# A two-layer vision tower on one core: retention phase rewritten around row-tiled scores, three groups in flight, and all three phases in one block

## The chip, the cores and the metric

One core of a Trainium2 chip runs the whole program. The metric is the device time of one execution in microseconds (us). The kernel before was run three times: 885.79, 884.14 and 886.79 us, median 885.79. Times below are from one profiled execution of it, unless they are said to be medians.

## The reference, cut to what matters

```python
h = tok(x)                                   # (8,1024,29) @ W + positions -> (8,1024,128)
h = h + retention_block(layernorm(h))        # 8 heads of 16, decay gamma_h ** (t-s), causal
h = h + moe(layernorm(h))                    # 6 experts, best one per token, hidden 512, gelu
h = h + attention(layernorm(h))              # one head of 128, softmax over the query axis
h = h + moe_by_image(layernorm(h))           # 16 experts, one for each of the 8 images

# retention_block
scores = q @ k^T / 4 * decay                 # per head
out    = scores @ v
normed = group_norm(out) * gn_weight + gn_bias
return silu(x @ W_G + normed) @ W_O

# moe (first): probs = softmax(x @ w_gating); gate = p1 / (p1 + p2 + 1e-9)
#              out = gate * (gelu(layernorm(x) * gamma @ w1[e]) @ w2[e])
```

Everything is float32. Matmuls on which a discrete choice depends are made as three passes over a high and a low part in a rounded format (fp32r); the others are plain f32, which TensorE runs as two passes.

## The kernel before, in words

There are 8192 tokens, 64 tiles of 128. The work has three phases, each in an `nc.Block()` of its own, so that the engines meet at the end of each.

**Phase 1** (`phase1`, lines 174 to 948) goes over 16 groups of 4 tiles (512 tokens; two groups are one image). Every engine runs a hand-written order of steps by `pipeline` (line 112), a loop body of two groups with some unrolled steps ahead and behind. In step `u`, group `u+1` is embedded, normalized and projected (`nxt`), group `u` goes through retention (`cur`), group `u-1` through group norm, silu and W_O (`prv`), and group `u-2` through routing (`prv2`); its rows are sent to memory in the order of the experts by GpSimd one step later. The tile names: `xnT` the normalized input transposed, `qT`, `kT`, `gT` its projections, `h` the running result, `ps_*` PSUM banks.

For each chunk of 128 tokens, retention is done as follows:
- GpSimd spreads q over eight copies with one head each unmasked: `q_head` (line 399), 128x1024, and once per group `q_in` (line 405), q with its decay.
- TensorE makes all 8 heads' scores with two full-height matmuls of 512 columns (line 452), into two PSUM banks.
- VectorE multiplies them by the decay matrix into `prob` (line 771, twice 512 columns), scales k by its decay into `k_out` (line 761), masks the new state (line 753) and carries the state with its decay (line 787).
- TensorE multiplies `prob` by the values with eight matmuls on column tiles 32 wide (line 476), one for each head, adds the carried state (line 483), makes v (line 442), transposes k (line 445) and makes the new state (line 464).

The rest of a step: ScalarE copies out of PSUM (line 616), takes squares (line 660) and roots as exp(-0.5 ln) (lines 620, 622, 673, 675), normalizes with four `Identity` activations a group (line 628) and computes `Silu` (line 695), for which a table is loaded (line 686) and the ln/exp table is loaded back (line 719). TensorE averages the squares (line 521). VectorE applies the norm (lines 830, 833), makes statistics (lines 734, 739), and routes with max, index and one-hot (lines 853 to 906). GpSimd scales the rows to send (`xn3`, `send`: lines 419, 425) and issues four indirect DMAs per group (line 387), one for each tile. These take up the slots between the `q_head` of the next group.

After the last group VectorE writes the experts' ends and tile tables (lines 921 to 939) and the gates (941 to 948), and SP pads each expert's region in `xs_dram` with six DMAs (line 358).

**Phase 2** (`phase2`, line 956) runs 37 tiles of 256 sorted rows through their expert: SP loads `xe` (line 1009), TensorE transposes and multiplies (1057, 1073 to 1075, 1083), GpSimd scatters the result back to `yt_dram` (1047). At its end it prepares the weights of the last layers (1089 to 1165).

**Phase 3** (`phase3`, line 1169) reads `yt_dram` back (`back`, line 1253), adds the experts' result to `h` (1558 for image 0 on VectorE; 1280 and 1284 for the others on GpSimd), and does attention and the last expert layer for 8 images.

The order of an engine is that of its instructions: a wait holds all that stands behind it on that engine. The line in which GpSimd's slots are set is

```python
pool.wait_ge(S["proj_sb"], 3 * u + 1)                   # line 396: q of this group copied out
pool.wait_ge(S["score"], 8 * u + 2 * c - 2)             # line 398: q_head buffer free again
pool.tensor_tensor(q_head[c % 2][:, :, :], qT[g]..., head_mask..., ALU.mult)
```

and phase 2 begins on SP with waits for the scattered rows, the pads and the expert weights (lines 1001 to 1004).

## Time and profile before

| what | value |
|---|---|
| device time, median of 3 runs | 885.79 us (884.14 to 886.79) |
| the profiled execution's own time | 884.17 us |
| span in its profile | 882.4 us |
| busy, share of the span | PE 85%, weight loads 59%, DVE 70%, POOL 48%, ACT 47% |
| phase 1 | from the start to the last row number of group 15, at 410 us |
| hand-over to phase 2, first expert matmul | 427.3 us |
| hand-over to phase 3 | from the last scatter at 560 us to the first attention score at 588 us |
| mean granted clock of TensorE | 0.952 of full |

In the profile PE is TensorE, DVE VectorE, ACT ScalarE, POOL GpSimd, SP the queue that issues most DMAs. An instruction's time runs from its start to its end. Matmuls overlap, so what one costs is read from the start of the next. An f32 matmul appears as two (its two passes). A `[x <-Y]` behind an instruction tells how long its engine was idle before it and who released it.

### The profile page before, as it was taken

How to read it: one execution, taken by the hardware profiler on the slowest of the kernel's cores; microseconds unless marked ns; L12 is line 12 of the kernel's file. 1: busy time of each engine (PE TensorE's matmuls, PEld its weight loads, DVE VectorE, ACT ScalarE, POOL GpSimd, SP SyncE). 2: the span in 40 equal slices, each digit the busy share in tenths (PEclk: the TensorE clock that was granted, in tenths of full speed). 3: DMA queues.
4: the chain of work that ended last, by engine and by line, in shares of the span. 5: the costliest groups of instructions: out<-in, count | busy, mean ns of one | idle time of the engine just before them, and what ended most of it. 6: DMA issues, size and time to landing. Idle time of an engine off the chain costs nothing. (4 is left out here: it accounts for less than half of the span.)

```text
span 882.4 us, 15713 instructions
## 1 busy us (share of the span) xinstructions
PE 748.5 (85%) x4614; PEld 519.1 (59%) x4614; DVE 614.8 (70%) x1862; ACT 411.7 (47%) x885; POOL 420.4 (48%) x391
## 2 busy tenths in 40 slices
PE   2999888888998889871699999359999999999983
PEld 1555555555555555551699999236665665666652
DVE  1579999999999999864355554456767767758643
ACT  2355665566555555671344444134534444344432
POOL 2455666677666766654156666313325235133010
PEclk9999999999999999975799999759999999999996
DMA  7300000000000000001352222210010110000001
GB/s 200 77 7 4 17 12 15 15 15 15 15 15 15 14 7 11 13 19 61 84 149 81 77 73 71 69 48 25 0 48 1 48 46 3 25 11 14 25 0 48
DMA packets 53854, 32.94 MB, mean 37 GB/s; under 512 B 14484, under 2 KB 50440, under 8 KB 53672
## 3 DMA queue, kind: packets, MB, share of 16 engines
q1 hardware_dynamic: 48664, 22.86, 10.0%
q0 software_dynamic: 4416, 9.09, 3.1%
q8 instruction: 27, 0.44, 0.2%
q10 hardware_dynamic: 720, 0.33, 0.1%
q14 instruction: 27, 0.22, 0.1%
HBM read 17.53 MB, written 14.72 MB: 37 GB/s over the span
## 5 line engine op out<-in xcount | busy, mean ns | idle before, releaser
L399 POOL TENSOR_TENSOR q_head<-qT,head_mask 128x1024 f32<-128x1024 f32 x64 | 120.9, 1900 | 86.9 <-ACT qT L616 84.9
L1460 ACT ACTIVATE p_prob<-p_ps_s,p_top_n 128x1024 f32<-128x1024 f32 x64 | 71.4, 1116 | 148.9 <-PE p_ps_a L1345 86.0
L1345 PE MATMUL p_ps_a<-p_prob,p_xs 128*128 128x512 f32 x256 | 121.5, 597 | 13.6 <-DVE p_xs L1540 13.5
L452 PE MATMUL ps_s<-q_head,kT 128*128 128x512 f32 x256 | 120.9, 595 | 0.1
L1532 DVE TENSOR_REDUCE p_top_n<-p_ps_s 128x1 f32<-128x1024 f32 x64 | 77.8, 1216 | 37.6 <-PE p_ps_s L1335 37.6
L1047 POOL DMA_INDIRECT yt_dram<-y_sb,to x74 | 71.4, 966 | 55.8 <-DVE y_sb L1146 42.2
L771 DVE TENSOR_TENSOR prob<-ps_s,decay 128x512 f32<-128x512 f32 x128 | 82.4, 678 | 6.6 <-PE ps_s L452 6.1
L1290 POOL TENSOR_TENSOR p_xn<-h,p_rs 128x512 f32<-128x512 f32 x14 | 14.3, 1039 | 138.6 <-DVE p_nm L1553 138.6
L387 POOL DMA_INDIRECT xs_dram<-send,row_i x64 | 64.7, 1010 | 24.1 <-issue 12.9
L1345 PEld LDWEIGHTS p_ps_a<-p_prob,p_xs 128*128 128x128 f32 x256 | 45.0, 190 | 52.3 <-issue 43.9
L1083 PE MATMUL ps_y<-w,hid 128*128 x592 | 72.0, 275 | 0.0
L628 ACT ACTIVATE xn<-h,nm,r 128x128 f32 (+1 forms) x128 | 52.7, 482 | 38.4 <-DVE nm L745 38.2
L1333 PE MATMUL p_ps_s<-p_x_hi,p_k_hi 128*128 128x512 f32 x128 | 68.4, 534 | 2.0 <-DVE p_k_lo L1546 1.5
L1083 PEld LDWEIGHTS ps_y<-w,hid 128*128 128x128 f32 x592 | 69.3, 192 | 0.0
L452 PEld LDWEIGHTS ps_s<-q_head,kT 128*128 128x128 f32 x256 | 43.7, 191 | 31.1 <-issue 26.6
L1110 ACT ACTIVATE hid<-ps_h 128x1024 f32<-128x1024 f32 x37 | 37.9, 1024 | 42.1 <-PE ps_h L1075 42.1
L1335 PE MATMUL p_ps_s<-p_x_hi,p_k_lo 128*128 128x512 f32 x128 | 51.1, 399 | 0.0
L616 ACT ACTIVATE v_pad<-ps_j 128x128 f32<-128x128 f32 x64 | 17.1, 267 | 72.8 <-DVE k_out L761 72.8
L1334 PE MATMUL p_ps_s<-p_x_lo,p_k_hi 128*128 128x512 f32 x128 | 50.8, 397 | 0.0
L1146 DVE COPY y_sb<-ps_y 128x256 f32<-128x256 f32 x37 | 15.7, 424 | 50.2 <-PE ps_y L1083 50.2
L1073 PE MATMUL ps_h<-x_hi,w_hi 128*128 128x256 f32 x148 | 45.7, 309 | 0.7 <-DVE w_lo L1140 0.7
L1074 PE MATMUL ps_h<-x_lo,w_hi 128*128 128x256 f32 x148 | 42.5, 287 | 0.0
(237 smaller groups left out, 1784.5 us busy)
## 6 DMA issues: line engine op xcount, KB each, us to landing
xe<-xs_dram SPq DMA_DIRECT2D x37, 129.0 KB, 2.2
out<-p_o_sb SPq DMA_DIRECT2D x16, 256.0 KB, 2.4
back<-yt_dram SPq DMA_DIRECT2D x7, 512.0 KB, 4.4
w<-in_L_ffn_w SPq DMA_DIRECT2D x12, 256.0 KB, 5.4
yt_dram<-y_sb,to POOLq DMA_INDIRECT x74
xs_dram<-send,row_i POOLq DMA_INDIRECT x64, 2.4
we<-in_L_ffn_We SPq DMA_DIRECT2D x4, 256.0 KB, 3.3
be<-in_L_ffn_be SPq DMA_DIRECT2D x1, 1024.0 KB, 5.3
```

Source lines behind the costliest of these rows:

```text
L387: pool.indirect_dma_start(out=m.xs_dram, out_offset=bass.IndirectOffsetOnAxis(ap=row_i[o][:, c:c + 1], axis=0), in_=send[o][:, c, :], in_o ...
L399: pool.tensor_tensor(q_head[c % 2][:, :, :], qT[g][:, c * P:(c + 1) * P].unsqueeze(1).to_broadcast([P, H, P]), head_mask[:, :].unsqueeze(2 ...
L452: pe.matmul(ps_s[half][:, :], kT[g][:, c * P:(c + 1) * P], q_head[c % 2][:, 4 * half:4 * half + 4, :], start=True, stop=True).then_inc(S[" ...
L628: ins = act.activation(dst(t), src(t), ACT.Identity, scale=r[:, t:t + 1], bias=nm[:, t:t + 1])
L771: dve.tensor_tensor(prob[c % 2][:, 4 * half:4 * half + 4, :], ps_s[half][:, :].rearrange("p (a t) -> p a t", a=4), decay[:, 4 * half:4 * h ...
L1047: pool.indirect_dma_start(out=m.yt_dram, in_=y_sb[(j - 1) % NY][:, s, :], in_offset=None, out_offset=bass.IndirectOffsetOnAxis(ap=to[(j - ...
L1083: mm = pe.matmul(ps_y[o][:, s * P:(s + 1) * P], hid[o][:, k, s * P:(s + 1) * P], m.w2[:, bass.ds(off + k * P, P)], start=(k == 0), stop=(k ...
L1333: pe.matmul(s, k_hi[g][:, ks], hi, start=True, stop=False)
L1335: mm = pe.matmul(s, k_lo[g][:, ks], hi, start=False, stop=True)
L1345: mm = pe.matmul(half(ps_a, hf), xs[kt % 2][:, :], half(prob[kt % 2], hf), start=(kt == 0), stop=(kt == TPB - 1))
L1460: act.activation(prob[kt % 2][:, :], ps_s[kt % 2][:, :], ACT.Exp, bias=top_n[:, kt:kt + 1], accum_out=sum_s[:, kt:kt + 1]).then_inc(S["exp ...
L1532: dve.tensor_reduce(top_n[:, kt:kt + 1], ps_s[kt % 2][:, :], AXX, ALU.max, negate=True).then_inc(S["top"], 1)
```

## The change

Phase 1 is written anew, the phases become functions that return one program part per engine, and one block runs the three parts of each engine behind one another.

1. **Scores by row tiles.** Heads are taken in pairs on 32 rows of the array. ScalarE copies q out of PSUM three times with a mask as scale (even heads, odd heads, all): `q2`, `qf`. Each chunk's scores are four matmuls with 32 rows and 256 columns, into four PSUM banks. GpSimd's `q_head` and `q_in` are gone. There is one set of four score banks and no longer two halves in turn.
2. **Decay carried by values.** v is scaled by gamma^-(t+1) when it is copied (`v_scale`), one 512-column VectorE multiply per group, and the scores are multiplied by a 0/1 causal matrix, 1024 columns at once. k needs no decay: four transposes per group and one copy by ScalarE. The state is accumulated in PSUM (an extra matmul by the identity adds the old one) and scaled as it is copied. The position's factor drops out in the group norm through a scaled epsilon (`eps_scale`), which GpSimd adds to the squares.
3. **One table.** silu(x) = x * exp(-ln(1 + exp(-x))): three ScalarE passes in place of one and two table loads.
4. **Three groups in flight.** Group n+2 is embedded and normalized, n+1 projected, n in retention, n-1 in group norm, silu and W_O, n-2 in routing, and n-3 sent. The steps are fully unrolled, -2 to 18.
5. **Work moved to GpSimd:** `x_lo`, `sqe`, `t2`, `tc`, the normalization `xn` (two passes) and `act_T`; the product for `send` moves to ScalarE.
6. **Routing** from the unnormalized h (transposed directly), with one-hot by comparison and the row numbers summed in PSUM. The gates are computed in phase 2 ahead of its first tile.
7. **Hand-overs.** No block ends between the phases. Pads come from a constant in memory and are issued by SP and ScalarE, three each. Phase 3's first reads wait for the scattered rows alone. The first `w_hi`, `w_lo` of phase 2 (now scaled by gamma) are made before its first rows arrive. GpSimd's work on image 1 waits until image 0 is normalized.

```diff
-        pe.matmul(ps_s[half][:, :], kT[g][:, c * P:(c + 1) * P],
-                  q_head[c % 2][:, 4 * half:4 * half + 4, :], start=True, stop=True)
+        for p in range(PAIRS):
+            rows = slice(32 * p, 32 * p + 32)
+            mm = pe.matmul(ps_s[:, p, 0:2 * P], kk[g][rows, cs], q2[g][rows, :, cs], start=True, stop=True)
+        mm.then_inc(S["score"], 1)
...
-    dve.tensor_tensor(prob[c % 2][:, 4 * half:4 * half + 4, :], ps_s[half]..., decay[...], ALU.mult)
+    dve.tensor_tensor(prob[c % 2]..., ps_s[:, :, 0:2 * P], causal..., ALU.mult).then_inc(S["prob"], 1)
...
+    def carry(n, c):
+        if cc > 0:
+            pe.matmul(ps_j[:, 0:P], ident[:, :], state[cc % 2][:, :], start=True, stop=False)
+        pe.matmul(ps_j[:, 0:P], k_out[g][:, c, :], v_pad[g][:, c, :, 0:4:3, :], start=(cc == 0), stop=True)
```

TensorE's new order (`step(n)`; `need` is a wait that is left out for counts of zero or less):

```diff
+            if cur: scores(n, 0)
+            if nx2: xt(n + 2)
+            if nx1: query(n + 1)
+            if p1:  variance(n - 1)          # waits for sqe(n - 1)
+            if cur: pv(n, 0); carry(n, 0); scores(n, 1)
+            if p2:  turn_h(n - 2)
+            if nx1: gating(n + 1); keys(n + 1)
+            if nx2: h0(n + 2)                # waits for prob(n, 1): same PSUM banks as the scores
+            if cur: pv(n, 1); carry(n, 1); scores(n, 2)
+            if p2:  logits(n - 2)
+            if nx1: values(n + 1)
+            if cur: pv(n, 2); carry(n, 2); scores(n, 3)
+            if nx1: turn_k(n + 1)
+            if p2:  places(n - 2)
+            if nx2: turn_x(n + 2)
+            if p1:  project_out(n - 1)       # waits for act_T(n - 1)
+            if cur: pv(n, 3); carry(n, 3)
```

The orders of the other engines in one step, in words of the code:

```diff
+ vector:  h1(n-2), carried(n-1,3), masked(n,0), stats(n-2), carried(n,0), masked(n,1), h0 add(n+2),
+          t1(n-1), nm2(n-2), carried(n,1), stats(n+2), masked(n,2), nm1(n+2), route(n-2), v_pad(n+1),
+          carried(n,2), masked(n,3), rows(n-2)
+ scalar:  sq(n-1), cen(n-1), xT(n+2), q x3(n+1), lvar, rstd(n-1), lv2, lv3, r3, r2(n-2), hT(n-2),
+          g(n+1), k(n+1), e1, e2, sg(n-1), lv1, r1(n+2), k_out(n+1), x_hi, xnT(n+2), send x4(n-2)
+ gpsimd:  x_lo(n+1), sqe(n-1), token and 4 indirect DMAs(n-3), t2, tc(n-1), xn x2(n+2), act_T(n-1)
```

```diff
-        for phase in (phase1, phase2, phase3):
-            with ExitStack() as ph:
-                phase(nc, ctx, ph, m, t, cst, out)
+        with nc.Block() as block:
+            @block.sync
+            def _(sp):
+                for phase in (first, second, third):
+                    phase.sync(sp)
...
-            sp.wait_ge(m.s_experts, 16 * N_EXPERT)
+        sp.wait_ge(m.s_experts, 16 * N_EXPERT)
+        sp.wait_ge(m.s_tables, m.n_tables)
...
+            if u == 1:
+                pool.wait_ge(m.s_gates, 8)
+                pool.wait_ge(S["xn0"], 2)
```

## Rows read from the trace of the kernel before

**Rows 1.** Windows: busy us of PE, PEld, DVE, ACT, POOL, then granted clock, DMA share, GB/s.
```profile
200.00:300.00 100.00, 89.43 (x640) 54.04 (x638) 90.44 (x281) 59.73 (x138) 68.02 (x52) 1.00 0.06 14
...
382.00:388.00 6.00, 3.76 (x54) 2.77 (x52) 5.31 (x35) 1.67 (x5) 1.66 (x2) 0.93 0.00 0
388.00:394.00 6.00, 3.83 (x10) 2.25 (x11) 1.64 (x5) 5.28 (x13) 3.32 (x4) 0.50 0.13 44
```

**Rows 2.** Timeline, 200 to 226 us: start, duration, engine; VectorE, then ScalarE, then GpSimd.
```profile
201.09 0.18 DVE L893 TENSOR_TENSOR row_e<-ps_m,next_row 128x24 f32<-128x24 f32 x1 [1.04 <-PE ps_m L601]
...
207.44 1.64 DVE L787 SCALAR_TENSOR_TENSOR state<-state,state_decay,s_new 128x128 f32<-128x128 f32 x1
...
213.02 0.87 DVE L734 BATCH_NORM_STATS2 stat<-h 128x6 f32 x4 [0.16 <-DVE h L818]
...
224.43 0.18 DVE L893 TENSOR_TENSOR row_e<-ps_m,next_row 128x24 f32<-128x24 f32 x1 [1.07 <-PE ps_m L601]
...
217.95 1.65 ACT L628 ACTIVATE xn<-h,nm,r 128x128 f32 x4
...
207.01 1.90 POOL L399 TENSOR_TENSOR q_head<-qT,head_mask 128x1024 f32<-128x1024 f32 x1
```

**Rows 3.** Timeline of TensorE, same stretch; what one costs is the next one's start.
```profile
202.50 0.65 PE L476 MATMUL ps_r<-prob,v_pad 128*32 128x128 f32 x16
203.07 0.49 PE L483 MATMUL ps_r<-q_in,state 128*128 128x128 f32 x2
203.40 1.88 PE L452 MATMUL ps_s<-q_head,kT 128*128 128x512 f32 x4
205.11 1.02 PE L511 MATMUL ps_m<-w_tok,xT_sb 128*128 128x512 f32 x2
...
222.97 0.63 PE L574 MATMUL ps_j<-p1x_lo,p1w_hi 128*128 128x512 f32 x2
```

**Rows 4.** Groups by line and shape, 0 to 340 us: count, busy us, mean ns, idle before.
```profile
L771 DVE TENSOR_TENSOR prob<-ps_s,decay 128x512 f32<-128x512 f32 x112 | 72.0, 678 | 6.4 <-PE ps_s L452 6.1
...
L387 POOL DMA_INDIRECT xs_dram<-send,row_i x44 | 44.7, 1015 | 8.7 <-issue 8.6
...
L405 POOL TENSOR_TENSOR q_in<-qT,q_decay 128x512 f32<-128x512 f32 x14 | 17.7, 1265 | 0.0
...
L830 DVE SCALAR_TENSOR_TENSOR t<-cen,gn_w,rstd 128x512 f32<-128x512 f32 x13 | 9.6, 742 | 0.0
...
L660 ACT ACTIVATE sq<-ps_r 128x512 f32<-128x512 f32 x13 | 7.5, 578 | 0.7 <-PE ps_r L483 0.7
```

**Rows 5.** Timeline: first scores, last value matmuls of group 15, its row numbers.
```profile
25.41 1.98 PE L452 MATMUL ps_s<-q_head,kT 128*128 128x512 f32 x4
...
385.24 0.65 PE L476 MATMUL ps_r<-prob,v_pad 128*32 128x128 f32 x16
...
409.93 0.17 DVE L906 CAST row_i<-row_f 128x4 uint32<-128x4 f32 x1
```

**Rows 6.** Timeline of the hand-over from phase 1 to phase 2.
```profile
415.07 0.96 POOL L387 DMA_INDIRECT xs_dram<-send,row_i  x1 [0.30 <-issue]
...
422.66 3.82 SPq L1009 DMA_DIRECT2D xe<-xs_dram  x4
...
427.25 0.55 PE L1073 MATMUL ps_h<-x_hi,w_hi 128*128 128x256 f32 x1 [0.67 <-DVE w_lo L1140]
```

**Rows 7.** DMA issues: KB each, us from issue to landing.
```profile
xs_dram<-send,row_i POOLq DMA_INDIRECT x64, 2.4
```

**Rows 8.** Timeline of the hand-over from phase 2 to phase 3.
```profile
559.53 0.96 POOL L1047 DMA_INDIRECT yt_dram<-y_sb,to  x1 [0.31 <-issue]
...
566.84 0.93 SPq L1253 DMA_DIRECT2D back<-yt_dram  x2
...
569.69 1.14 DVE L1558 SCALAR_TENSOR_TENSOR h<-back,gate,h 128x128 f32<-128x128 f32 x4 [4.54 <-DMA back<-yt_dram]
...
574.60 3.23 DVE L1558 SCALAR_TENSOR_TENSOR h<-back,gate,h 128x128 f32<-128x128 f32 x4
```

More of the change, by code:

```diff
@@ new lines, in tower, with _ @@
+        with ExitStack() as ph:
+            m.w1 = ph.enter_context(nc.sbuf_tensor("w1", [P, E0 * HID], F32))
+            m.w2 = ph.enter_context(nc.sbuf_tensor("w2", [P, E0 * HID], F32))
+            with ExitStack() as ph1:
+                first = phase1(nc, ctx, ph1, m, t, cst, out)
+            with ExitStack() as ph2:
+                second = phase2(nc, ctx, ph2, m, t, cst, out)
+        with ExitStack() as ph3:
+            third = phase3(nc, ctx, ph3, m, t, cst, out)
+        with nc.Block() as block:
[3 more added lines that the diff above has]
+                    phase.sync(sp)
+            @block.gpsimd
+            def _(pool):
+                for phase in (first, second, third):
+                    phase.gpsimd(pool)
+            @block.tensor
+            def _(pe):
+                for phase in (first, second, third):
+                    phase.tensor(pe)
+            @block.scalar
+            def _(act):
+                for phase in (first, second, third):
+                    phase.scalar(act)
+            @block.vector
+            def _(dve):
+                for phase in (first, second, third):
+                    phase.vector(dve)
@@ L215, in phase1 @@
-    nm1, nm2 = (sb(f"nm{i}", [P, GT]) for i in (1, 2))
-    inv2 = sb("inv2", [P, GT])
-    v3 = sb("v3", [P, GT])
-    xn = sb("xn", [P, GT, P])
-    xnT = [sb(f"xnT{i}", [P, GN]) for i in (0, 1)]
-    x_hi, x_lo = (sb(n, [P, GN], F32R) for n in ("p1x_hi", "p1x_lo"))
-    w_hi = [sb(f"p1w_hi{i}", [P, P], F32R) for i in range(3)]
-    w_lo = [sb(f"p1w_lo{i}", [P, P], F32R) for i in range(3)]
-    qT = [sb(f"qT{i}", [P, GN]) for i in (0, 1)]
-    kT = [sb(f"kT{i}", [P, GN]) for i in (0, 1)]
-    gT = [sb(f"gT{i}", [P, GN]) for i in (0, 1)]
@@ L227, in phase1 @@
-    q_in = [sb(f"q_in{i}", [P, GT, P]) for i in (0, 1)]
-    q_head = [sb(f"q_head{i}", [P, H, P]) for i in (0, 1)]
-    k_out = [sb(f"k_out{i}", [P, P]) for i in (0, 1)]
-    v_pad = [sb(f"v_pad{i}", [P, H // 2, 4, DH]) for i in (0, 1)]
+    lv1, r1, nm1 = (sb(n, [P, GT]) for n in ("lv1", "r1", "nm1"))
+    lv2, r2, lv3, r3, nm2 = (sb(n, [P, GT]) for n in ("lv2", "r2", "lv3", "r3", "nm2"))
+    xn = sb("xn", [P, GT, P])
+    xnT = sb("xnT", [P, GN])
+    x_hi = sb("x_hi", [P, GN], F32R)
+    x_lo = sb("x_lo", [P, GN], F32R)
@@ L235, in phase1 @@
+    sqe = sb("sqe", [P, GN])
     cen = sb("cen", [P, GN])
[L236 removed]
     lvar = sb("lvar", [P, GN])
@@ L950, in need @@
-def need(eng, s, count):
-    if count > 0:
-        eng.wait_ge(s, count)
+    ps_s = psum("ps_s", [P, PAIRS, GN])
+    ps_j = psum("ps_j", [P, GN])
+    ps_r = psum("ps_r", [P, GN])
+    ps_m = [psum(f"ps_m{i}", [P, GN]) for i in (0, 1)]
+    names = ("setup_ps setup_sb w_parts wgate xt_ps xT h0_ps h0 st1 r1 nm1 xn xnT_ps x_hi xnT x_lo q_ps q k_ps k "
+             "g_ps g v_ps v_pad kT_ps k_out score prob pv st_ps state sq cen sqe var_ps rstd t1 t2 tc sig act_T "
+             "wo_ps h1 st2 r2 nm2 hT_ps hT lg_ps route pos_ps row send token").split()
```

2449 lines of the change are left out of this document (1235 added, 1214 removed).

## The prediction

> **What bounds the kernel now.** I read the windows first. In the steady part of phase 1 TensorE is busy 89 and VectorE 90 of 100 us, GpSimd 68, ScalarE 60, at the full clock (2.4 GHz) [rows 1]. Two engines are nearly full. The timeline gives the length of a step: routing of one group and of the next begin at 201.09 and 224.43, 23.34 us apart [rows 2]. Part of VectorE's time is no work: the state update took 1.64 us while GpSimd ran `q_head` from 207.01 to 208.91, and ended with it [rows 2]. On TensorE the two full-height score matmuls of a chunk cost 205.11 - 203.40 = 1.71 us, four times a step 6.8 us; the eight value matmuls on column tiles cost 0.57 us, the state's 0.33 [rows 3]. Phase 1 has a first scores start at 25.41, the last value matmuls at 385.24 and the last row numbers at 409.93 [rows 5]. The hand-overs come next: rows in flight until 418, first load 422.66, first matmul 427.25 [rows 6]; last scatter 559.53, first read 566.84, first use 569.69 [rows 8]. The inside of phases 2 and 3 is not touched, and I leave it as it is.
>
> **Work of a step, after.** Prices on TensorE: an f32 pass of 512 columns 0.43 us (four in 1.71), of 128 columns 0.11, an fp32r pass 0.23 (two in 0.63, one in about 0.40) [rows 3]. The scores as row tiles are not in the trace. Lower bound: the column tiles' 0.57 us [rows 3]; upper bound: no overlap, eight passes of 256 columns, 1.71 us. I take 0.9, nearer to the column tiles, but with four times their width to load as weights. Behind the column tiles the change of tiling is at most 0.1 us: 0.33 for two passes that cost 0.22 [rows 3].
>
> The Trainium skill (TensorEngine Tiling (Array Packing), Key Properties) says that a change of tiling mode drains TensorE, which speaks against eight more changes a step; by the row it is 8 x 0.1 us, which the 0.9 holds already. The skill's page TensorE: Matmul & The Clock Gate (Measured speedup vs the span model) gives 3.07 times for four row tiles; by that the scores would cost 0.56 us and the sum below would be some 11 us lower, an estimate that no run here has shown yet.
>
> So TensorE has 23.34 x 0.89 = 20.8 us now, loses 4 x 0.8 for scores and 0.6 for the embedding (also row-tiled), gains 0.9 for the identity matmuls of the state: about 17.9. VectorE: four masks of 1024 columns at 1.2 (two of 0.68, less one start) [rows 4], statistics twice 1.5 (0.87 for the first half of one [rows 2], 0.6 estimated for the rest), `h0`, `h1`, `v_pad`, `t1` 0.7 each, small operations 3: about 13.5. ScalarE: 14 copies or functions of 512 columns at about 0.5 in a row (0.58 alone [rows 4]), `send` 1.65 [rows 2], small ones 2: about 10.7, without its two table loads. GpSimd: six passes of 512 columns with two inputs at 1.1 to 1.27 [rows 4], four indirect DMAs at 1.0 [rows 4] plus 0.3 idle each [rows 6], `tc` 0.6 (one input; not in the trace, bounds 0.3 and 1.27, I take half), gaps: about 15. No engine is full at 18. What bounds is then the order.
>
> **The loop that sets the step.** Let 0 be the moment when GpSimd has `act_T(n-1)`. TensorE makes `project_out` (eight passes of 128, 0.9) and `pv(n,3)` (0.9), ready at 1.8. ScalarE comes later: it still has `x_hi`, `xnT` of group n+2, just transposed, and then `send` (1.65), so `sq(n)` runs 2.6 to 3.2. GpSimd `sqe` 1.27: 4.5. `variance` 0.86 and its way to the end: 5.4 (its root is off the path, ready before `t1`). Behind it on TensorE stand `pv(n+1,0)` 0.9, `carry` 0.4, `scores` 0.9, `turn_h` 0.5, `gating` and `keys` 0.7 each, `h0` 0.4: 9.9. On VectorE `t1(n)` is queued behind the `h0` addition: 0.7 and 0.74 [rows 4]: 11.35. GpSimd's scatter (token, four indirect DMAs, 5.6) runs from 4.6 to 10.2 beside that and just fits. Then `t2` 1.3 and `tc` 0.75: 13.4; `e1`, `e2`, `sg`, each waiting for the last, 0.6 each: 15.2; `lv1`, `r1`, queued behind them, 0.6: 15.8; `nm1` 0.2; the two `xn` passes 2.4: 18.4; `act_T` 1.4: **19.8 us a step**, where it was 23.34.
>
> The cost of the moved parts: every GpSimd pass that is new stands on this loop but `x_lo`; ScalarE's third q copy and the two table loads do not (they are beside TensorE's wait). `masked(n,3)` ends at about 19.9, level with `project_out`: VectorE is next in line if the loop gets shorter.
>
> **Start and end.** The first scores come later: group 1's embedding, statistics (1.5), root, two GpSimd passes (2.4) and transposes stand before `scores(0,0)` on TensorE, and `x_lo(0)` is on GpSimd. I get 31 us for 25.41 [rows 5]. Steps 0, 1, 2 lack stages: 13, 18.8 and 19.4; thirteen more at 19.8 make 308.6 in all. The last value matmuls then start at 31 + 308.6 - 1 = 338.6 for 385.24: -46.6. From there to the last row numbers, at the half clock (1.2 GHz) that the drain of the pipeline has now [rows 1]: pv 1.3, `sq` 0.6, `sqe` 1.3, the scatter of group 13 5.6 (with variance and root beside it), `t2` to `act_T` 5.2, W_O 2.1, `h1` 0.7, transposes, copy and logits 3.7, route 1.8, places and rows 1.6: 23.9, where it is 24.7 [rows 5]. Together -47.4.
>
> **Hand-overs.** The last scatter ends at 415.07 + 0.96 and lands 2.4 later [rows 6, 7], at 418.4; the load that waits for it starts at 422.66. Without the block's end the 4.3 go, and 0.6 more as `w_lo` is made early: -4.9. Pads by two queues and the gates (about 3 us on VectorE) are hidden by the 8 us of that scatter; without this cover they would cost 1 to 3. Into phase 3: 559.53 + 0.96 + 2.4 = 562.9 against 566.84 [rows 8]: -3.9; the weight preparation on VectorE ends at about 565 and stays hidden behind the read. The second half of image 0 took 3.23 us for the first half's 1.14 [rows 8], as GpSimd worked on image 1 beside it; that waits now: -2.1. What is late next is GpSimd's own image 1, wanted 15 us later. Sum -10.9.
>
> **Sum:** -47.4 - 10.9 = -58.3. The profiled execution took 884.17, 1.6 below the median, so it comes to 825.9, as a median to **827 us**.
>
> **Rivals.**
> *A shorter loop* (chance 0.2). If score tiles cost the 0.57 of the column tiles, both scores on the loop give 0.7 back, and if VectorE reaches `t1` before the scatter is over, GpSimd's own round decides: `sqe`, scatter, `t2`, `tc`, the sigmoid, root, `xn`, `act_T`, 18.2 us. That is 1.6 x 15 steps = 24 us less: 803. For it speaks that column tiles do overlap threefold; against it, that `t1` stands behind nine TensorE pieces.
> *Score tiles that don't run side by side* (0.13): 0.8 for each of two scores on the loop, 1.6 x 16 = 26: 853. It is also the case in which the change does not do what it says on TensorE. Against it speak the column tiles [rows 3].
> *GpSimd and VectorE in each other's way* (0.14). The row of 1.64 us shows VectorE held until GpSimd's pass was over [rows 2], and GpSimd gets seven such passes a step with `tc`. On the loop `t1` and `nm1` can be hit, and `route` ahead of `v_pad` and `masked(n,3)`: 1 to 1.3 us each time; at 1.5 us a step over 16 it is 24: 851. By my order GpSimd is scattering at `t1` and idle at `nm1`, so I count none. The Trainium skill (SBUF — State Buffer, SBUF: two separate sides) states it as an exclusive lock for a whole instruction, against VectorE instructions with two SBUF inputs; by that rule, the trace agrees.
> *The clock: slower than before* (0.05). Where TensorE had 3.83 of 6 us busy, the granted clock was 0.50, that is 1.2 GHz, and it had been 0.93 with 3.76 of 6 just before; at 89 of 100 it is 1.00 [rows 1]. After the change TensorE has about 17.9 of 19.8 us, with one wait of near 2 us before `pv(n,2)`. If the half level were granted in the steps, some 9 us of TensorE's pieces on the loop double: 29 us a step, +147 over 16 steps, about 974. From 40% of the steps at the half level on, the kernel is slower than before. The busy share speaks against it.
>
> **Chances.** The forecast 0.48 (own range 812 to 843, one us a step either way), the rivals 0.2, 0.13, 0.14 and 0.05. For eight in ten: from the shorter loop less half a us a step, 795, to the two dear cases and a few us, 860. About 0.3% (2.7 us) is what a measurement of this kernel can tell from no change. Faster 0.94: all but the clock and a sliver for no change; same 0.01; slower 0.05.
>
> **What would show it.** Right: steps of 19 to 20.5 us between two `next_row` copies; the score rows with starts of the next instruction 0.6 to 1.2 us later; GpSimd busy about 75% and its `t2` released by `t1`; ScalarE without table loads; first xe load within 1 us of the last scatter's landing; first scores near 31 us, row numbers of group 15 near 362. Wrong: `t2` released by GpSimd's own scatter (shorter loop); score pieces of 1.7 us; `t1`, `nm1` or `route` of 1.2 us and more; a granted clock under 1.00 between 60 and 330 us. More than 3 us of change inside phases 2 or 3 would also break the sum.

## The result and the profile after

The changed kernel takes 861.8 us in the median (859.7 to 863.4), the kernel before 885.2 on the same chip: a ratio of 0.973, 95% interval 0.971 to 0.976. It is 23 us faster; 58 were forecast. The profiled execution of it took 863.4 us with a span of 861.6, so the two spans to compare are 882.4 and 861.6: 20.8 us.

Where they went can be laid out along the marks of [rows 5, 6, 8]. These are the same marks in the timeline of the changed kernel:

```profile
30.14 1.02 PE L473 MATMUL p_ps_s<-p_q,p_kk 32*128 32x256 f32 x8 [0.26 <-DVE p_wgate L882]
...
374.16 1.08 PE L484 MATMUL p_ps_r<-p_prob,p_v_pad 128*32 128x128 f32 x16
...
400.39 0.18 DVE L813 TENSOR_REDUCE p_row_i<-p_row 128x4 uint32<-128x24 f32 x1
...
401.72 3.19 ACTq L290 DMA_DIRECT2D xs_dram<-const_pads  x3
...
405.19 1.07 POOL L365 DMA_INDIRECT xs_dram<-p_send,p_row_i  x1 [0.30 <-issue]
...
410.83 3.82 SPq L986 DMA_DIRECT2D xe<-xs_dram  x4
...
414.83 0.58 PE L1048 MATMUL ps_h<-x_hi,w_hi 128*128 128x256 f32 x1
...
547.18 0.95 POOL L1021 DMA_INDIRECT yt_dram<-y_sb,to  x1 [0.30 <-issue]
...
552.72 1.14 DVE L1574 SCALAR_TENSOR_TENSOR h<-back,gate,h 128x128 f32<-128x128 f32 x4
...
556.28 1.14 DVE L1574 SCALAR_TENSOR_TENSOR h<-back,gate,h 128x128 f32<-128x128 f32 x4
...
567.34 0.47 PE L1344 MATMUL p_ps_s<-p_x_hi,p_k_hi 128*128 128x512 f32 x1 [1.50 <-DVE p_k_lo L1561]
```

Phase 3's first attention scores in the timeline of the kernel before:

```profile
587.76 0.76 PE L1333 MATMUL p_ps_s<-p_x_hi,p_k_hi 128*128 128x512 f32 x1 [1.50 <-DVE p_k_lo L1546]
```

Stretch by stretch, in us (before, after, difference, forecast):

```
start to first scores                       25.4    30.1    +4.7    +5.6
first scores to last value matmuls         359.8   344.0   -15.8   -52.2
last value matmuls to last row numbers      24.7    26.2    +1.5    -0.8
last row numbers to first expert matmul     17.3    14.4    -2.9    -4.9
expert phase, to its last scatter's end    133.2   133.3    +0.1     0.0
last scatter to first attention scores      27.3    19.2    -8.1    -6.0
attention phase, with what lies around      294.6   294.3   -0.3     0.0
```

All but one line are within some 2 us of the forecast, the third with the other sign. The second one misses 36, and it is the sixteen steps of the first phase. A window over their steady part, with the columns of [rows 1]:

```profile
100.00:370.00 270.00, 228.72 (x2158) 162.96 (x2156) 157.12 (x456) 145.55 (x315) 156.51 (x142) 0.89 0.06 15
```

VectorE fell from 90% to 58%, as the work removed says. But TensorE is still busy 85% of the time, and its granted clock, 1.00 before, has a mean of 0.89: it spends part of each step at 1.2 GHz. The mean of twelve steady steps, from one `project_out` to the next, is 22.7 us, where 19.8 were forecast and 23.34 stood before.

One such step in the timeline of the changed kernel, all engines in order of time (start, duration, engine, and at the end of a line how long the engine had stood and for whom):

```profile
197.70 1.27 POOL L387 TENSOR_TENSOR p_act_T<-p_tc,p_sg 128x512 f32<-128x512 f32 x1
...
198.31 0.27 DVE L778 TENSOR_TENSOR p_state<-p_ps_j,p_state_scale 128x128 f32<-128x128 f32 x1
...
198.68 0.60 PE L559 MATMUL p_ps_j<-next_row,ident 128*128 128x30 f32 x2 [0.88 <-DVE oh L799]
...
200.15 1.91 PE L528 MATMUL p_ps_m<-p_wo,p_act_T 128*128 128x128 f32 x8
...
203.84 0.60 ACT L657 ACTIVATE p_sq<-p_ps_r 128x512 f32<-128x512 f32 x1 [0.84 <-PE p_ps_r L489]
...
207.90 0.71 PE L473 MATMUL p_ps_s<-p_q,p_kk 32*128 32x256 f32 x8
208.55 0.65 PE L539 MATMUL p_ps_j<-ident,h 128*128 128x128 f32 x4
...
211.70 0.68 DVE L840 TENSOR_TENSOR p_t<-p_cen,p_rstd 128x512 f32<-128x512 f32 x1
...
212.47 1.26 POOL L371 TENSOR_TENSOR p_t<-p_t,p_gT 128x512 f32<-128x512 f32 x1 [0.63 <-DVE p_t L840]
...
213.82 1.93 POOL L374 TENSOR_SCALAR p_tc<-p_t 128x512 f32<-128x512 f32 x1
...
215.78 0.63 ACT L707 ACTIVATE p_e<-p_tc 128x512 f32<-128x512 f32 x1 [4.56 <-POOL p_tc L374]
...
218.05 0.20 ACT L718 ACTIVATE p_r<-p_lv 128x4 f32<-128x4 f32 x1
218.29 0.16 DVE L854 SCALAR_TENSOR_TENSOR p_nm<-p_mv,p_r 128x4 f32<-128x4 f32 x1 [2.77 <-ACT p_r L718]
...
218.53 1.04 POOL L379 TENSOR_TENSOR p_xn<-h,p_r 128x512 f32<-128x512 f32 x1 [2.78 <-DVE p_nm L854]
218.58 0.18 DVE L791 TENSOR_TENSOR p_eq<-p_ps_j,p_top 128x24 f32<-128x24 f32 x1
218.79 0.82 DVE L794 TENSOR_TENSOR p_e<-p_eq,p_expert_up 128x24 f32<-128x24 f32 x1
...
218.81 0.80 PE L509 MATMUL p_ps_j<-p_state,ident 128*128 128x128 f32 x2 [2.18 <-DVE p_eq L791]
...
219.65 1.04 POOL L382 TENSOR_TENSOR p_xn<-p_xn,p_nm 128x512 f32<-128x512 f32 x1
219.86 0.87 DVE L799 TENSOR_TENSOR oh<-p_e,p_c 128x24 bf16<-128x24 f32 x1
219.96 1.24 PE L473 MATMUL p_ps_s<-p_q,p_kk 32*128 32x256 f32 x8
220.65 1.27 POOL L387 TENSOR_TENSOR p_act_T<-p_tc,p_sg 128x512 f32<-128x512 f32 x1
...
221.13 1.11 PE L459 MATMUL p_ps_m<-ident,p_kk 128*128 128x128 f32 x4
...
222.49 1.09 PE L418 MATMUL p_ps_m<-ident,p_xn 128*128 128x128 f32 x4
```

Three things are to be seen. `tc`, the clamp on GpSimd, takes 1.93 us; the forecast gave it 0.6. `act_T` is ready at 221.92, but the next `project_out` starts at 223.37, 1.45 us late: TensorE's `carry(n,2)` stood 2.18 us for `eq` of `route(n-2)`, since both use the bank `ps_j`, and VectorE had `route` queued behind `nm1`, which waits through ScalarE for the clamp. And behind that idle time the pieces cost double: `scores(n,3)` 1.17 us from start to start, where `scores(n,1)` costs 0.65; `project_out` (the one at 200.15) 1.84.

The clock in the step before, while it is low, in the step shown, and over the end of a step in which it stays up:

```profile
188.00:197.60 9.60, 6.94 (x84) 5.22 (x80) 6.08 (x20) 2.65 (x6) 5.56 (x5) 1.00 0.03 9
197.80:204.40 6.60, 5.72 (x46) 4.73 (x45) 2.90 (x7) 3.77 (x9) 2.45 (x2) 0.50 0.01 2
204.60:218.00 13.40, 11.45 (x118) 7.55 (x114) 7.98 (x24) 8.20 (x18) 8.50 (x8) 1.00 0.10 25
284.00:300.00 16.00, 11.43 (x120) 7.55 (x120) 9.21 (x26) 10.97 (x25) 8.89 (x10) 1.00 0.01 4
```

The steps are not all alike. The level falls in nine of the twelve steady steps, between 0.7 us before and 1.8 us after the start of `carry(n,2)`, and stays at 1.2 GHz for 6.8 us. In all nine it covers `project_out`, but only in three of them, the step shown among them, `scores(n,3)` too. In the other three steps it does not fall, and `project_out` takes 1.06 us.

There is a second wait on the same bank: before the row numbers' matmuls (`places`, at 198.68 for the step before) TensorE stood 0.88 us. The view names `oh`, but that had ended at 197.78; `places` also waits for `carried(n,2)`, the copy of the state that frees `ps_j`, and that ended at 198.58, queued behind `route` and `v_pad`. In nine of the twelve steps this wait is 0.4 to 0.9 us.

The waits in the clamp's chain and of `carry(n,2)` summed over the stretch 100 to 370 us (us in total, times, longest):

```profile
ACT p_e L707 <- POOL p_tc L374: 59.0, 13, 4.9
DVE p_nm L854 <- ACT p_r L718: 33.3, 11, 3.1
...
PE p_ps_j L509 <- DVE p_eq L791: 26.8, 11, 2.5
```

These gave three suspects, each to be taken away alone: the clamp's price, the order of `route` and `nm1`, and the lower clock.

### The profile page after: what moved, and what is told of

It is laid out like the page before. It is cut to its first block, busy times and chain, and to the rows that moved or that the text cites. A ratio compares the mean times of both kernels' runs of the same rounds, so it can differ in the third digit from the quotient of the medians.

```text
span 861.6 us, 15159 instructions
## 1 busy us (share of the span) xinstructions
PE 718.4 (83%) x5080; PEld 529.4 (61%) x5080; DVE 496.8 (58%) x1426; ACT 384.1 (45%) x788; POOL 378.8 (44%) x389
## 3 DMA queue, kind: packets, MB, share of 16 engines
HBM read 18.90 MB, written 14.72 MB: 39 GB/s over the span
## 4 chain that ended last, share of the span: by engine, by line
PE 48%; POOL 17%; issue 13%; DVE 12%; ACT 8%; DMA 1%; SPq 0%; POOLq 0%; DVEq 0%; ACTq 0%
PE p_ps_a L1356 9%; PE ps_y L1058 8%; POOL xs_dram L365 6%; POOL p_tc L374 4%; POOL p_t L371 2%; POOL p_sqe L350 2%; PE p_ps_m L528 2%; PE ps_h L1048 2%; PE ps_h L1049 2%; PE ps_h L1050 2%; DVE p_top_n L1547 2%; PE p_ps_s L1344 2%; PE p_ps_s L1346 2%; PE p_ps_s L1345 2%; PE p_ps_f L1421 2%
## 5 line engine op out<-in xcount | busy, mean ns | idle before, releaser
L1356 PE MATMUL p_ps_a<-p_prob,p_xs 128*128 128x512 f32 x256 | 123.2, 605 | 13.5 <-DVE p_xs L1555 13.4
L768 DVE TENSOR_TENSOR p_prob<-p_ps_s,p_causal 128x1024 f32<-128x1024 f32 x64 | 77.7, 1214 | 22.9 <-PE p_ps_s L473 22.9
L365 POOL DMA_INDIRECT xs_dram<-p_send,p_row_i x64 | 63.6, 994 | 34.8 <-issue 29.0
L484 PE MATMUL p_ps_r<-p_prob,p_v_pad 128*32 128x128 f32 x1024 | 46.0, 303 | 6.2 <-DVE p_prob L768 6.2
L473 PE MATMUL p_ps_s<-p_q,p_kk 32*128 32x256 f32 x512 | 48.3, 448 | 0.3 <-DVE p_wgate L882 0.3
L509 PE MATMUL p_ps_j<-p_state,ident 128*128 128x128 f32 x96 | 21.0, 302 | 29.2 <-DVE p_eq L791 29.2
L379 POOL TENSOR_TENSOR p_xn<-h,p_r 128x512 f32<-128x512 f32 x16 | 16.7, 1042 | 62.8 <-DVE p_nm L854 62.8
L707 ACT ACTIVATE p_e<-p_tc 128x512 f32<-128x512 f32 x16 | 10.1, 629 | 73.7 <-POOL p_tc L374 73.7
L484 PEld LDWEIGHTS p_ps_r<-p_prob,p_v_pad 128*32 128x32 f32 x1024 | 26.5, 117 | 26.7 <-issue 14.4
```

The source lines that it names most:

```text
L365: pool.indirect_dma_start(out=m.xs_dram, out_offset=bass.IndirectOffsetOnAxis(ap=row_i[o][:, c:c + 1], axis=0), in_=send[o][:, c, :], in_o ...
L484: mm = pe.matmul(ps_r[32 * pr:32 * pr + 32, c * P:(c + 1) * P], v_pad[g][:, c, pr, 2 * r:2 * r + 2, :], prob[c % 2][:, 2 * pr + r, :], sta ...
L768: dve.tensor_tensor(prob[c % 2][:, :, :].rearrange("p (a r) t -> p a (r t)", r=2), ps_s[:, :, 0:2 * P], causal[:, :, :].rearrange("p (a r) ...
L1356: mm = pe.matmul(half(ps_a, hf), xs[kt % 2][:, :], half(prob[kt % 2], hf), start=(kt == 0), stop=(kt == TPB - 1))
```

## The experiments

For each: median, ratio to the kernel before with its interval, mean of twelve steady steps (between starts of `project_out`, first phase), granted clock from 100 to 340 us.

```
                  us     ratio (95%)             step us   clock
changed kernel    861.8  0.973 (0.971 to 0.976)  22.7      0.87
e1_route_first    858.0  0.970 (0.966 to 0.975)  22.1      0.88
e2_no_clamp       814.2  0.922 (0.919 to 0.925)  19.5      0.98
e3_both           805.2  0.911 (0.908 to 0.913)  18.5      0.98
e4_fill           852.4  0.963 (0.960 to 0.966)  21.5      1.00
e5_order_fill     843.4  0.953 (0.951 to 0.956)  20.8      0.99
e6_clamp_vector   821.8  0.930 (0.928 to 0.932)  19.5      0.97
e7_scores_twice   866.2  0.981 (0.978 to 0.984)  22.8      0.93
e8_vector_early   800.8  0.905 (0.903 to 0.908)  18.4      0.97
e9_silu_table     814.0  0.921 (0.919 to 0.923)  19.5      0.98
e10_max_only      855.8  one run                 22.2      0.89
e11_silu_order    799.1  0.904 (0.903 to 0.906)  18.3      0.97
e12_silu_early    818.6  0.927 (0.925 to 0.929)  19.5      0.97
e13_silu_vector   794.5  0.899 (0.896 to 0.902)  18.1      0.96
e14_act_first     797.9  0.903 (0.900 to 0.906)  18.1      0.97
e15_early_twice   807.8  0.917 (0.914 to 0.919)  18.9      0.98
```

**The order of route and nm1.**

```diff
-            if nx2:   # nm1(n+2), ahead of route
-                dve.wait_ge(S["r1"], 2 * (n + 3))
-                dve.scalar_tensor_tensor(nm1 ...)
             if p2:
                 route(n - 2)
+            if nx2:   # nm1(n+2), behind route
+                dve.wait_ge(S["r1"], 2 * (n + 3))
+                dve.scalar_tensor_tensor(nm1 ...)
```

> Only the order of two pieces on VectorE: route(n-2) stands before nm1(n+2), which waits for ScalarE's r1 behind the three passes of the sigmoid. Everything is computed. Theory (a wait that the prediction passed over: TensorE's carry(n,2) stands 2.18 us for eq of route(n-2) in the shared bank, and project_out comes 1.45 us after act_T, through carry, scores, turn_k and turn_x at the lower clock): project_out starts at act_T's end, the step falls from 23.2 to about 21.8 us, the whole by about 20 us, to 840 (835 to 847). Rival (the wait is slack, and GpSimd's chain t2, tc, act_T alone sets the step; project_out would come as late for turn_x, which needs xn): no change, 858 to 864. Rival (the clock): the idle time only moves, to between turn_k and turn_x, and project_out still runs at the lower clock: 850 to 858.

858.0 us: 4 us, not 20. The intervals of the two ratios overlap (0.966 to 0.975, and 0.971 to 0.976), so in the whole time even the 4 us are not clear of noise; the mean step of the profile is 0.6 us shorter. The wait of `carry(n,2)` is gone, and the time is not. TensorE's timeline of e1 says where it is:

```profile
217.90 0.38 PE L559 MATMUL p_ps_j<-next_row,ident 128*128 128x30 f32 x2 [1.08 <-issue]
...
219.25 1.12 PE L418 MATMUL p_ps_m<-ident,p_xn 128*128 128x128 f32 x4 [0.87 <-POOL p_xn L382]
220.47 2.08 PE L528 MATMUL p_ps_m<-p_wo,p_act_T 128*128 128x128 f32 x8
```

TensorE does its pieces early at full clock and then stands 1.08 us before `places` (1.36 to 1.39 us in the other eleven steps) and 0.87 us before `turn_x`, for `xn`. The first of these is the shared bank again: `carried(n,2)`, which `places` waits for, is now queued behind `nm1` (it ends at 217.80). So the new order took one wait on `ps_j` away and made another longer. `project_out` now starts as soon as `act_T` allows, but at the lower clock, and takes 2.08 us. The third expectation (the idle time only moves) held, at its upper end; the time alone does not tell it from the second (858 to 864), the trace does.

**The clamp left out.**

```diff
-                pool.wait_ge(S["t2"], n)
-                need(pool, S["sig"], 3 * (n - 1))
-                pool.tensor_scalar(tc[:, :], t2[:, :], SILU_MIN, 3e38, ALU.max, ALU.min).then_inc(S["tc"], 1)
...
-                act.activation(e1[:, :], tc[:, :], ACT.Exp, scale=-1.0).then_inc(S["sig"], 1)
+                act.activation(e1[:, :], t2[:, :], ACT.Exp, scale=-1.0).then_inc(S["sig"], 1)
```

> Leaves out the clamp of the gated value at -44 (GpSimd's TENSOR_SCALAR tc, 1.93 us a step); e1 and act_T read t2. Theory (tc's size is the mis-sized term: 1.93 us where the prediction took 0.6): tc, e1, e2, sg, lv1, r1, nm1, xn and act_T all come 1.9 us earlier, the wait of carry(n,2) moves with nm1, so the step falls by 1.9 us to 21.3 us and the whole by 27 to 31 us, to 833 (829 to 838). Rival (another chain, TensorE's order or the scatter of GpSimd, is as long): less than 8 us, 854 or more.

814.2 us, 48 less, and 3.2 us a step: more than the operation itself takes, and far under the 829 to 838 that I expected. The clock went from 0.87 to 0.98 with it.

> e1 and e2 together (the clamp is left out). Theory (the two terms are in a row): the gains add, the step falls to 19.9 us, the whole to 812 (806 to 820). Rival (another loop lies close behind, TensorE's pieces or t1 behind h0 on VectorE): less than the sum, with the step at 20.5 us or more, 825 or more.

805.2 us, just under the range; step 18.5. Next to e2 the order of `route` is worth 0.9 us a step, where next to the changed kernel it was 0.6. In e2 TensorE stands 0.45 us before `carry(n,2)` and 0.87 us before `places`; in e3 both waits are gone, and 0.4 us before `turn_x` and 0.57 before `project_out` stand there instead.

**The clock alone.** In the time in which TensorE waits for `route`, it gets matmuls that nobody reads:

```diff
                 pv(n, 2)
+                if nx1:
+                    pe.wait_ge(S["k"], n + 2)
+                    for _ in range(8):
+                        pe.matmul(ps_m[1][:, :], w_hi[0][:, :], x_hi[:, :], start=True, stop=True)
                 carry(n, 2)
```

> Eight more matmuls of 512 columns (0.23 us each) into TensorE's free bank between pv(n,2) and carry(n,2), in the time in which it waits for route; their result is written over by turn_k and read by nobody. No wait goes. Theory (the half clock that follows the idle 2.18 us is a term by itself: carry, scores(n,3), turn_k and turn_x take about 1.4 us more than at full clock, and project_out 0.9 more): the granted clock goes from 0.89 to near 1.00 in the steady stretch, and the step falls by 1.4 to 2.3 us, the whole by 20 to 34 us, to 835 (828 to 842). Rival (the clock is a by-product: at act_T's end TensorE stands anyway): less than 6 us, 856 or more; slower than 864 if the filling pushes carry back.

852.4 us with more work for TensorE. The steady window of e4:

```profile
100.00:340.00 240.00, 211.99 (x2094) 148.52 (x2095) 147.80 (x429) 136.15 (x297) 147.60 (x135) 1.00 0.06 16
```

The clock is 1.00, and TensorE still stands 0.6 us for `eq` behind the filling, so the filling itself delays nothing there. The step falls by 1.2 us, a little less than the lower bound of what I expected; the whole gains 9 us, not 20 to 34. The steady steps account for 12 x 1.2 = 14; the first `project_out` comes 4.8 us later (69.25 for 64.5), as in the first steps the filling is not in idle time.

> e1_route_first, and six matmuls of 512 columns that nobody reads, in TensorE's idle time ahead of turn_x (written over by turn_x). Everything of the kernel is computed. e1 gave 4 us instead of 20: its TensorE stood 1.1 and 0.9 us before turn_x instead of 2.2 us before carry(n,2), and project_out took 2.08 us, the scores after it 1.24 at the lower clock. Theory (clock): with the idle time filled the granted clock is near 1.00, project_out takes 1.1 us, and the step falls from 22.9 to 21 us or less, the whole to 828 (820 to 834). Rival (no clock effect on the loop, GpSimd's chain ends when it ends): 852 to 860.

843.4 us, and 1.3 us a step less than e1: between theory and rival. With e4 it says that the lower clock costs 1.2 to 1.3 us of each step, and that the order of `route` is worth 0.7 at full clock.

**The clamp on VectorE** (the same operation between `stats(n+2)` and `masked(n,2)`, and `route` first):

> Everything is computed: the clamp is taken by VectorE, between its statistics of x(n+2) and masked(n,2), and route stands before nm1. Theory (it was GpSimd's price of this operation, 1.93 us, and not the operation): VectorE takes 0.4 to 0.7 us for it, of which some lies in its wait; the whole comes to 812 (806 to 820), close to the 805 without a clamp. Rival (VectorE is late in that stretch, masked(n,2) and nm1 move back by as much as GpSimd saved): 835 or more.

821.8 us, just outside what I expected. Its steps at full clock are 19.0 and 19.45 us by turns where those of e3, without a clamp, are 18.30 and 18.75: 0.7 us more, for an operation of 0.40. TensorE waits 0.5 us a step for `masked(n,2)`, which stands behind the clamp on VectorE, and 0.2 in e3. The groups of the clamp, by line and shape, in e6 on VectorE and in e10 on GpSimd (first fence e6, second e10):

```profile
L850 DVE TENSOR_SCALAR p_tc<-p_t 128x512 f32<-128x512 f32 x15 | 6.0, 399 | 1.6 <-POOL p_t L371 1.6
```

```profile
L374 POOL TENSOR_SCALAR p_tc<-p_t 128x512 f32<-128x512 f32 x13 | 19.4, 1490 | 1.1
```

VectorE needs 0.40 us where GpSimd needs 1.93.

**One operation instead of two.**

```diff
-                pool.tensor_scalar(tc[:, :], t2[:, :], SILU_MIN, 3e38, ALU.max, ALU.min).then_inc(S["tc"], 1)
+                pool.tensor_scalar(tc[:, :], t2[:, :], SILU_MIN, None, ALU.max).then_inc(S["tc"], 1)
```

> The changed kernel with the clamp on GpSimd as one operation (max) instead of two (max, min); the upper bound 3e38 never acts. Theory (its price of 1.93 us goes by the operations on each element): 1.3 us, and the whole falls by 10 us or more, to 850. Rival (the price is that of this instruction on GpSimd, whatever its operations): 1.93 us still, and 860 to 864.

1.49 us for 1.93, 0.5 us a step, 855.8 us in one run: between the two expectations. All sixteen clamps of the changed kernel took 1.91 to 1.93 us and all sixteen of e10 1.48 to 1.49, whatever ran beside them. One operation with one input still costs more than GpSimd's addition of two inputs in the same profile, 1.27.

**Is TensorE's work on the loop?** Each score matmul twice (`for p in 2 * list(range(PAIRS))`):

> Each score matmul of the changed kernel is issued twice into the same place (the second writes the same values), so TensorE has four more sets of row tiles a step, 0.65 us each at full clock. Theory (TensorE's pieces are partly on the loop: c=0 and c=1 stand between project_out and the variance or before rstd, c=2 beside it): about 1.3 of the 2.6 us a step, less what a fuller TensorE gets back in clock: the whole 875 (862 to 890). Rival (TensorE as the bound): 2.6 us a step or more, 903. Rival (its pieces are all beside GpSimd's chain): 858 to 866.

866.2 us. Four more sets of row tiles a step cost 0.1 us a step; a doubled set takes 1.08 us from start to start for 0.65, so 4 x 0.43 = 1.7 us of work were taken in. Part of it is paid back: the clock rose from 0.87 to 0.93. In e4 a rise by 0.13 was worth 1.2 us a step, so by an estimate the 0.06 are worth some 0.6, and some 0.7 of the 1.7 us do lie on the loop. The time is inside the theory's range and at the edge of the last rival's; the rival of TensorE as the bound (903) is out. TensorE was busy and not the bound.

**The single ACT table undone.** ScalarE's Silu makes `act_T` from `t2`, with a table load on each side; the clamp, `e1`, `e2`, `sg` and GpSimd's `act_T` go.

```diff
-                act.wait_ge(S["tc"], n)
-                act.activation(e1[:, :], tc[:, :], ACT.Exp, scale=-1.0).then_inc(S["sig"], 1)
-                act.activation(e2[:, :], e1[:, :], ACT.Ln, bias=one[:, 0:1]).then_inc(S["sig"], 1)
-                act.activation(sg[:, :], e2[:, :], ACT.Exp, scale=-1.0).then_inc(S["sig"], 1)
+                act.preload_act_table_set("silu_and_others")
+                act.wait_ge(S["t2"], n)
+                need(act, S["wo_ps"], n - 1)
+                act.activation(act_T[:, :], t2[:, :], ACT.Silu).then_inc(S["act_T"], 1)
+                act.preload_act_table_set(LN_EXP)
```

> Undoes one part of the change, the single ACT table: t2 goes through ScalarE's Silu straight to act_T, with a load of its table before and of the exp-ln table after, and the clamp, e1, e2, sg and GpSimd's act_T are gone. Theory (the way around the table costs more than the two loads): act_T comes 1.9 + 2.0 + 2.4 us earlier on its own chain, while r1, nm1 and xn come 1.9 us (the clamp) and 2.0 - 0.6 - 1.3 = 0.1 us earlier; project_out stands behind turn_x, so the step falls by about 2.5 to 3 us, as in e2: 812 (804 to 820). Rival (the loads of about 1.3 us stand in a row with the chain, as in the kernel before): 835 or more.

814.0 us, as expected, and the same as e2, which has the way around the table but no clamp. ScalarE in the timeline of e9:

```profile
207.99 1.28 ACT L701 ACT_TABLE_LOAD   x1
210.51 0.63 ACT L704 ACTIVATE p_act_T<-p_t 128x512 f32<-128x512 f32 x1 [1.24 <-POOL p_t L373]
211.15 1.28 ACT L705 ACT_TABLE_LOAD   x1
212.45 0.30 ACT L708 ACTIVATE p_lv<-p_mv,eps 128x4 f32<-128x4 f32 x1
```

The first load is over before `t2` arrives and costs nothing; the second is on the path. From the start of Silu to that of `lv1` it is 1.94 us; from `e1` to `lv1` in the changed kernel it is 1.96. So the single table, taken by itself, won nothing, and with the clamp that it needs it lost 3.2 us a step.

> e9_silu_table and e1_route_first together, everything computed. In e9 the wait of carry(n,2) for route was 0.45 us and the clock near full. Theory: route first takes that wait and the 0.8 us instructions of route that stand beside GpSimd's xn: step 18.7 us as in e3_both, 803 (798 to 810). Rival (the sequence through project_out behind turn_x sets it): 810 to 816.

799.1 us; as expected, with a step of 18.3.

**The chain shortened.** `t1`, `t2` and the clamp on VectorE ahead of `h0(n+2)`, `route` ahead of `nm1`:

```diff
+                dve.tensor_tensor(t1[:, :], cen[:, :], rstd[:, :], ALU.mult).then_inc(S["t1"], 1)
+                dve.wait_ge(S["t1"], n)
+                dve.wait_ge(S["g"], n)
+                dve.tensor_tensor(t2[:, :], t1[:, :], gT[(n - 1) % 3][:, :], ALU.add).then_inc(S["t2"], 1)
+                dve.wait_ge(S["t2"], n)
+                need(dve, S["act_T"], n - 1)
+                dve.tensor_scalar(tc[:, :], t2[:, :], SILU_MIN, 3e38, ALU.max, ALU.min).then_inc(S["tc"], 1)
             if nx2:
                 dve.wait_ge(S["h0_ps"], n + 3)
...
-                dve.tensor_tensor(t1[:, :], cen[:, :], rstd[:, :], ALU.mult).then_inc(S["t1"], 1)
```

> Everything is computed. t1, t2 and the clamp stand on VectorE ahead of h0 of the group n+2 (they waited behind it, and t2 behind GpSimd's four scatters), and route before nm1. Against e6_clamp_vector (822) t1 starts at masked(n,1)'s end instead of 1.8 us later, and t2 takes 0.7 us on VectorE instead of 1.26 on GpSimd; h0, and with it scores(n,2), comes 0.6 us later. Theory (the loop still goes through t1, t2, the sigmoid and xn, and TensorE has some 17 us of work a step): the step falls by 1.5 to 2 us, TensorE's idle time is short enough for full clock, 795 (788 to 805). Rival (xn's statistics, stats(n+2) behind h0, become the later branch, so nothing is won): 815 to 825.

800.8 us, inside. The step of 18.4 us is longer than what I expected, 17.5 to 18.

> e11 with t1 and t2 on VectorE ahead of h0, and with project_out ahead of turn_x on TensorE, which then no longer waits for xn. Everything is computed. Theory: act_T is there 3 us earlier, and the loop from act_T to act_T is shorter than TensorE's own work, so TensorE with its some 16.5 us at full clock becomes the bound: step 17.0 to 17.5 us, whole 780 (772 to 790). Rival (xn behind stats and the second table load is the later branch: lv1 cannot start before the load ends): 798 to 805.

818.6 us: a miss, 18 us slower than e8. VectorE's `t1` and `t2` were early and `act_T` too, but I had swapped `turn_x` and `project_out`:

```diff
+            if p1:
+                project_out(n - 1)
             if nx2:
                 turn_x(n + 2)
-            if p1:
-                project_out(n - 1)
```

In the timeline of e12 ScalarE has `x_hi` and `xnT` a microsecond later, then the four `send` passes, and only then `sq`; GpSimd's `sqe` and TensorE's `variance` wait:

```profile
202.00 1.28 POOL L345 TENSOR_TENSOR p_x_lo<-p_xnT,p_x_hi 128x512 fp32r<-128x512 f32 x1 [3.07 <-ACT p_xnT L640]
...
203.34 0.58 ACT L647 ACTIVATE p_sq<-p_ps_r 128x512 f32<-128x512 f32 x1
...
205.32 1.13 PE L508 MATMUL p_ps_m<-p_sqe,p_average 128*128 128x512 f32 x2 [1.49 <-POOL p_sqe L351]
```

> e12 with TensorE's old order (turn_x ahead of project_out); everything computed. In e12 project_out ahead of turn_x made x_hi, xnT and the four send passes of ScalarE a microsecond later, and sq with them, so variance waited 1.49 us for sqe. Theory (that one swap cost e12 its gain): step from 19.5 to 17.8 us, the whole 794 (788 to 802). Rival (t1 and t2 ahead of h0 are what hurts, by scores(n,2)): 810 or more.

794.5 us: the swap alone had cost 24 us, 1.4 a step. This has the lowest median of the versions that compute everything (its interval touches that of e14 below): 0.899 of the kernel before (0.896 to 0.902), 0.924 of the changed one (0.899 / 0.973).

> e8_vector_early with act_T ahead of xn on GpSimd (sg is there 3 us before nm1). Everything is computed. Theory (in e8 TensorE still stands 0.57 us before project_out for act_T, whose 1.27 us lie behind xn): step from 18.4 to 17.8 us, the whole 792 (788 to 798). Rival (the time goes into the wait for k_out or for sqe, as in e12): 799 to 803.

797.9 us and 18.1 us a step for 18.4: 0.3 us, half of the 0.57 that TensorE stood for `act_T`, at the upper end of the time expected. The ratio's interval touches that of e8, so the gain of 2 to 3 us is likely, not sure.

> e8_vector_early with each score matmul issued twice into the same place, as in e7. In the changed kernel 2.6 us of additional TensorE work a step cost 0.3. Theory (with the chain shortened TensorE is the bound, 16.2 of 18.1 us busy): the step grows by 2 us or more, the whole to 835 (825 to 845). Rival (another chain sets the step still): 801 to 812.

807.8 us: the theory fell. The steady window of e15:

```profile
100.00:340.00 240.00, 226.58 (x2556) 166.77 (x2555) 161.58 (x495) 154.32 (x331) 124.19 (x127) 0.98 0.07 18
```

TensorE is busy 94% at nearly full clock, and the step grew by only 0.5 us (18.39 to 18.90), about one of the four additions of 0.43 (1.08 - 0.65). So even at 18.4 us TensorE alone does not set the step: it had room for three of the four. That a chain through all engines sets it, with about one set of scores on it, is the reading that fits; it was not shown further. The forecast's ladder has one set in its sum; its rivals reckon with two.

## Why the prediction was wrong

**What held.** The bound was read rightly as an order and not an engine (e7, e15). The start (30.1 for 31) and the untouched phases came out, the drain (26.2 for 23.9) within 2.3 us; it has the same clamp in it, and from `t2` to `act_T` took 6.7 us for 5.2. That both hand-overs together agree (-11.0 for -10.9) is luck: one gave 2.0 less and the other 2.1 more. The row tiles run side by side: 0.65 us a set, from 207.90 to 208.55, at the low end of the bounds 0.57 to 1.71 and nearer to the prediction's other estimate, 0.56, than to the 0.9 that I took. The rival "score tiles that don't run side by side" is out. So is "a shorter loop": GpSimd stood 0.63 us for `t1` before `t2`, its scatter over. GpSimd was busy 58% of the time (156.51 of 270), not about 75%.

**The step that failed** is "the loop that sets the step", 19.8 us for 22.7. Three of its terms:

*`tc` 0.6 (bounds 0.3 and 1.27).* The mechanism was right and the size was not: 1.93 us, outside the bounds. I had bounded a GpSimd pass with one input from above by its passes with two, 1.27. With that price the ladder's `tc` step of 0.75 is some 2.0, 1.3 us a step more. e10 (1.49 us with one operation, step 0.5 shorter), e2 and e6 show that all of it lies on the loop; from e5 to e3, both near full clock, the step falls by 2.3 us without it.

*The wait of `carry(n,2)`, which the ladder does not have.* I let TensorE's pieces run through to `turn_x` and looked only at what `act_T` waits for. But `carry(n,2)` shares a bank with the logits, its release is VectorE's `eq`, and that stood behind `nm1`, which is at the very end of the chain. Worth 0.6 us a step at the changed kernel's clock (e1), 0.7 at full clock (e4 to e5), 0.9 without the clamp (e2 to e3). These figures are those of the order of `route` and `nm1`, with the wait of `places` on the same bank in them.

*The clock.* I had it as a rival with 0.05, in the form of steps wholly at 1.2 GHz that make the kernel slower than before. What came is a third thing: in nine of twelve steps the level falls for 6.8 us about the end of the idle time before `carry(n,2)`, mean 0.87 to 0.89. It costs 1.2 to 1.3 us a step (e4, e5 against e1). The forecast wrote "one wait of near 2 us" down and priced it at full clock.

The three are 1.3 + 1.2 + 0.7 = 3.2 us, where 2.9 were missing; over twelve steady steps 2.9 us is 35 of the 36 us. The check the other way: e5 has the order and nearly the full clock and stands at 20.8; less 1.3 for the clamp it is 19.5, and the ladder said 19.8. Laid on the ladder, the step shown says the same: from `act_T` ready at 198.97, `project_out` starts 1.2 us late and `sq` at 4.9 for 2.6; `t1` ends at 13.4 for 11.35, `tc` at 16.8 for 13.4, `act_T` at 22.95 for 19.8. So 2.1 us are lost ahead of `t1`, on TensorE, 1.3 in `tc`, and nothing behind it. The terms are not independent: leaving out the clamp shortens the idle time and brings the clock back, so e2 gains 3.2 us from an operation of 1.93, and mending the order without the clamp lets the idle time move in front of `places` and `turn_x`, so e1 gains nearly nothing.

*GpSimd and VectorE in each other's way*, a rival with 0.14, came true as a mechanism, at a smaller price than its 1.5 us a step. `e6` and `oh` of `route` took 0.82 and 0.87 us beside GpSimd's `xn`, and 0.18 each in e1, where GpSimd is idle at that time: 1.3 us more in sum. Both come after `eq`, which `carry(n,2)` waits for, but ahead of `carried(n,2)`, which `places` waits for, and there TensorE stands 0.87 us in each step of e2 and e4. So part of what the order of `route` is worth is theirs, at most those 0.87 us a step; how much was not separated.

*Hand-over 1* gave 2.9 of 4.9 us. The last scatter of rows ended at 406.26 and, by an estimate with the 2.4 us of [rows 7], landed at 408.7; the load started at 410.83. In the waits of SyncE's queue of the changed kernel the padding rows are what it waited for:

```profile
SPq L980 <- DMA xs_dram<-const_pads: 4.5, 1, 4.5
SPq L981 <- DMA xs_dram<-p_send,p_row_i: 0.2, 1, 0.2
```

They were issued at 401.7 and took until about 410.7: the cover of "8 us of that scatter" was 7 us (401.4 to 408.7), and they need 9. This is argued from the trace; a kernel without that wait would read rows not yet written, and it wasn't tried.

*Hand-over 2* gave 8.1 for 6.0. The second half of image 0 took 1.14 us for 3.23, as said; `nm` between the halves, 1.50 us before, is 0.16 now, which I had not counted. The first use came 4.6 us after the last scatter's end where it was 9.2 before (552.72 - 548.13, and 569.69 - 560.49), 4.6 us for the 3.9 of the forecast; it now starts as VectorE's weight preparation ends (552.81), so that is no longer hidden.

**What stays open:** which idle time exactly makes the clock fall. In the changed kernel TensorE stands 2.4 to 2.5 us before `carry(n,2)` in eleven of the twelve steps, and the level falls in nine of the twelve. In e2 it stands 0.45, 0.87 and up to 1.1 us at three places of a step, and the clock is full in all its steps up to 305 us. In e6 TensorE stands 0.82 and 0.57 us before `turn_x` and `project_out` in each step; ten of the twelve steps are 19.0 to 19.5 us long at full clock, two are 20.8 and 20.9, with `project_out` at the lower one.
